# The general path's flag loaded ahead of the store, and its element-wise work moved from VectorE to ScalarE and GpSimd

## The edit

SyncE waits for the flag and loads it before it waits for y and issues the store; the branch follows the issue, and the wait for the store stands inside the general path and once more behind it. VectorE has no part in the general path any more, and so loads no flag and has no branch there. Its work there is done by ScalarE, which copies sums from PSUM to SBUF, and by GpSimd, which multiplies, adds and clips. Both wait for the flag, load it and branch. TensorE's part is as it was.

```diff
@@ -131,6 +131,8 @@
         l0 = sb("l0", [P, 2, GR])
         l1 = sb("l1", [P, GR // Q])
         l2 = sb("l2", [P, GR // Q])
+        again_sb = sb("again_sb", [P, GC])
+        again_head = sb("again_head", [P, 2, GR // Q])
         y_sb = sb("y_sb", [Q, ROWS // Q])
 
         ft = ctx.enter_context(nc.psum_tensor("ft", [P, MIXES, GC], F32))
@@ -174,6 +176,10 @@
         low_maxed = sem("low_maxed")
         low_totalled = sem("low_totalled")
         redo_known = sem("redo_known")
+        again_copied = sem("again_copied")
+        again_mixed = sem("again_mixed")
+        again_clipped = sem("again_clipped")
+        again_layer = sem("again_layer")
         again_landed = [sem(f"again_landed{c}") for c in range(SLOTS)]
         again_used = [sem(f"again_used{c}") for c in range(SLOTS)]
 
@@ -205,12 +211,12 @@
                 sp.dma_start(x_ring[:, HC * a:HC * b],
                              x_last[:, HC * a:HC * b]).then_inc(piece_landed[k], 16)
 
+            sp.wait_ge(redo_known, 1)
+            general = sp.value_load(redo[:, :], min_val=0, max_val=1)
             sp.wait_ge(y_ready, GROUPS)
             sp.dma_start(out, y_sb[:, :]).then_inc(out_stored, 16)
-            sp.wait_ge(redo_known, 1)
-            general = sp.value_load(redo[:, :], min_val=0, max_val=1)
-            sp.wait_ge(out_stored, 16)
             with sp.If(general != 0):
+                sp.wait_ge(out_stored, 16)
                 halves = x_last.rearrange("p (h t n) -> p h t n", h=2, n=HC)
                 for c in range(SLOTS):
                     for a in (0, T // 2):
@@ -245,6 +252,40 @@
             pool.wait_ge(blocks_set, 2 * Q)
             pool.wait_ge(row_landed, 16)
             nc.gpsimd.partition_broadcast(ut[:, :, :].rearrange("p k n -> p (k n)"), row_sb[:, 0:2 * ROWS]).then_inc(ut_spread, 1)
+
+            pool.wait_ge(redo_known, 1)
+            with pool.If(pool.value_load(redo[:, :], min_val=0, max_val=1) != 0):
+
+                raw = again_sb[:, :].rearrange("p (h s r) -> p h s r", h=2, s=2)
+                us, them = (by_side[:, k].rearrange("p (h s r) -> p h s r", h=2, s=2) for k in range(2))
+                both = mixed[:, :].rearrange("p (h s r) -> p h s r", h=2, s=2)
+                for g in range(GROUPS):
+                    pool.wait_ge(again_copied, g + 1)
+                    for h in range(2):
+                        row = GR * g + HR * h
+                        for s in range(2):
+                            nc.gpsimd.tensor_tensor(us[:, h, s], raw[:, h, s], ut[:, 0, row:row + HR],
+                                                    ALU.mult).then_inc(again_mixed, 1)
+                            nc.gpsimd.tensor_tensor(them[:, h, s], raw[:, h, s], ut[:, 1, row:row + HR],
+                                                    ALU.mult).then_inc(again_mixed, 1)
+                    pool.wait_ge(again_mixed, 12 * g + 8)
+                    for h in range(2):
+                        for s in range(2):
+                            nc.gpsimd.tensor_tensor(both[:, h, s], us[:, h, s], them[:, h, 1 - s],
+                                                    ALU.add).then_inc(again_mixed, 1)
+                    pool.wait_ge(again_mixed, 12 * g + 12)
+                    for h in range(2):
+                        for s in range(2):
+                            clipped = nc.gpsimd.tensor_scalar(l0[:, s, HR * h:HR * h + HR], both[:, h, s], 0.0, 1.0,
+                                                              ALU.max, ALU.min)
+                            if h == 1 and s == 1:
+                                clipped.then_inc(l0_ready, 1)
+                            else:
+                                clipped.then_inc(again_clipped, 1)
+                    pool.wait_ge(again_clipped, 3 * (g + 1))
+                    for i, (to, ready) in enumerate(((l1, l1_ready), (l2, l2_ready))):
+                        pool.wait_ge(again_layer, 2 * g + i + 1)
+                        nc.gpsimd.tensor_scalar(to[:, :], again_head[:, i], 0.0, 1.0, ALU.max, ALU.min).then_inc(ready, 1)
 
         @block.scalar
         def _(act):
@@ -274,6 +315,19 @@
                 act.wait_ge(piece_landed[k], 16)
                 act.wait_ge(checked, i - 1)
                 sum_low(k % 2, HC * a, HC * b, low_sums[:, i:i + 1])
+
+            act.wait_ge(redo_known, 1)
+            with act.If(act.value_load(redo[:, :], min_val=0, max_val=1) != 0):
+                act.wait_ge(out_stored, 16)
+                for g in range(GROUPS):
+                    act.wait_ge(again_used[SLOTS - 1], g + 1)
+                    nc.scalar.activation(again_sb[:, :], ft[:, g], ACT.Copy).then_inc(again_copied, 1)
+                    act.wait_ge(h1_done, GROUPS + g + 1)
+                    nc.scalar.activation(again_head[:, 0], head_sums(0), ACT.Copy).then_inc(again_layer, 1)
+                    act.wait_ge(h2_done, GROUPS + g + 1)
+                    nc.scalar.activation(again_head[:, 1], head_sums(1), ACT.Copy).then_inc(again_layer, 1)
+                    act.wait_ge(hy_done, GROUPS + g + 1)
+                    nc.scalar.activation(y_sb[:, GR // Q * g:GR // Q * (g + 1)], head_sums(2), ACT.Copy).then_inc(y_ready, 1)
 
         @block.tensor
         def _(pe):
@@ -484,18 +538,6 @@
             clip_l2(FULL)
             copy_y(FULL, FULL)
 
-            dve.wait_ge(redo_known, 1)
-            general = dve.value_load(redo[:, :], min_val=0, max_val=1)
-            with dve.If(general != 0):
-                dve.wait_ge(out_stored, 16)
-                with dve.Fori(0, GROUPS) as g:
-                    dve.wait_ge(again_used[SLOTS - 1], g + 1)
-                    for i in range(4):
-                        mix(i, g + MIXES, ft[:, g], g * GR, GR)
-                    clip_l1(g + GROUPS)
-                    clip_l2(g + GROUPS)
-                    copy_y(g + GROUPS, g)
-
 
 def kernel(r_us, r_them, r_w_in, r_b_in, L0_rec_W_ft, L0_rec_b_ft, L0_rec_W1, L0_rec_b1, L0_rec_W2, L0_rec_b2,
            L0_rec_Wo, L0_rec_bo):
```

## The program it belongs to

```python
def _L0_rec_ref(us, them, w_in, b_in, W_ft, b_ft, W1, b1, W2, b2, Wo, bo):
    w = w_in @ W_ft + b_ft          # 1024 x 5128 by 5128 x 128
    b = b_in @ W_ft + b_ft
    l0 = us * jnp.concatenate([w, b], axis=1) + them * jnp.concatenate([b, w], axis=1)
    l0 = jnp.clip(l0, 0.0, 1.0)
    l1 = jnp.clip(l0 @ W1 + b1, 0.0, 1.0)     # 256 -> 32
    l2 = jnp.clip(l1 @ W2 + b2, 0.0, 1.0)     # 32 -> 32
    return l2 @ Wo + bo                       # 1024 x 1
```

## The kernel as it stood

| | |
|---|---|
| median of 3 runs | 118.78 us (118.48 to 118.79) |
| profiled execution, its own time | 118.72 us |
| its span in the trace | 116.9 us |
| TensorE busy | 94.1 us (81%) |
| VectorE busy | 79.1 us (68%) |
| ScalarE busy | 78.2 us (67%) |
| GpSimd busy | 4.8 us (4%) |
| DMA, mean over the span | 384 GB/s, 44.85 MB |

### Its profile

The page is one execution under the profiler, slowest core; times in us unless marked ns, Lnnn a source line. Parts: engine busy times, 40 slices in busy tenths (PEclk is TensorE's granted clock), DMA queues, the critical chain, the costliest instruction groups (busy, mean ns, idle before and its releaser), DMA issues.

```text
span 116.9 us, 1566 instructions
## 1 busy us (share of the span) xinstructions
PE 94.1 (81%) x516; PEld 72.1 (62%) x516; DVE 79.1 (68%) x150; ACT 78.2 (67%) x67; POOL 4.8 (4%) x15
## 2 busy tenths in 40 slices
PE   0059256998888894999989697999999999999951
PEld 0045043776555582767568465676689889899940
DVE  1349282999999995562845698366658955597561
ACT  0333061957859583865959669596998887799900
POOL 1266000000000000000000000000000000000000
PEclk9999955589999999999999999999999999999999
DMA  3999999999999999999999999999999999999100
GB/s 67 413 455 398 443 443 437 404 437 432 437 421 415 432 440 421 409 437 437 432 421 415 437 437 432 409 421 412 429 421 421 415 423 418 414 405 364 38 0 10
DMA packets 5135, 44.85 MB, mean 384 GB/s; under 512 B 596, under 2 KB 1000, under 8 KB 1928
## 3 DMA queue, kind: packets, MB, share of 16 engines
q1 hardware_dynamic: 4904, 44.57, 91.2%
q10 hardware_dynamic: 224, 0.19, 0.5%
HBM read 44.75 MB, written 0.00 MB: 383 GB/s over the span
## 4 chain that ended last, share of the span: by engine, by line
DMA 50%; PE 28%; DVE 13%; issue 5%; SPq 2%; ACT 0%; DVEq 0%; ACTq 0%
DMA x_ring<-x_main 50%; PE ft L284 13%; PE ft L285 12%; DVE x_unit L387 7%; DVE w_low L381 2%; SPq L196 1%; PE bc L295 1%; DVE mixed L413 1%; PE bc L305 1%; DVE w_high L380 1%; SPq L195 1%; PE bc L309 1%; DVE by_side L406 1%; PE bc L312 1%; DVE by_side L377 1%
## 5 line engine op out<-in xcount | busy, mean ns | idle before, releaser
L259 ACT ACTIVATE low_copy<-x_ring 128x2048 uint8<-128x2048 uint16 (+7 forms) x33 | 74.9, 2270 | 30.1 <-DMA x_ring<-x_main 27.2
L284 PE MATMUL ft<-x_unit,w_high 128*128 128x512 f32 (+1 forms) x200 | 71.8, 375 | 11.7 <-DVE x_unit L387 11.3
L285 PE MATMUL ft<-x_unit,w_low 128*128 128x512 f32 (+1 forms) x200 | 68.5, 359 | 0.0
L387 DVE CAST x_unit<-x_ring 128x1024 fp32r<-128x1024 f32 (+3 forms) x84 | 53.8, 688 | 21.7 <-DMA x_ring<-x_main 15.3
L284 PEld LDWEIGHTS ft<-x_unit,w_high 128*128 128x128 f32 x200 | 39.2, 196 | 25.0 <-issue 7.8
L285 PEld LDWEIGHTS ft<-x_unit,w_low 128*128 128x128 f32 x200 | 39.4, 197 | 4.5
L292 PE MATMUL ft<-xr_sb,small_sb 32*128 32x512 f32 (+1 forms) x10 | 2.1, 947 | 7.2 <-DMA xr_sb<-x_rem 7.2
L381 DVE TENSOR_TENSOR w_low<-w_sb,by_side 128x512 fp32r<-128x512 f32 x10 | 6.8, 684 | 0.0
L377 DVE TENSOR_SCALAR by_side<-w_sb 128x512 uint32<-128x512 uint32 x10 | 4.2, 419 | 3.3 <-DMA w_sb<-w_main 3.3
L259 ACT ACTIVATION_READ_ACCUMULATOR low_copy<-x_ring 128x1 f32 (+1 forms) x33 | 6.2, 187 | 0.0
L292 PEld LDWEIGHTS ft<-xr_sb,small_sb 32*128 32x128 f32 x10 | 1.2, 312 | 7.3 <-issue 7.1
(11 more groups left out here) (24 smaller groups left out, 15.0 us busy)
## 6 DMA issues: line engine op xcount, KB each, us to landing
x_ring<-x_main SPq DMA_DIRECT2D x13, 2048.0 KB, 21.2
x_ring<-x_last SPq DMA_DIRECT2D x7, 1024.0 KB, 18.5
x_ring<-x_main SPq DMA_DIRECT2D x4, 1024.0 KB, 16.4
w_sb<-w_main SPq DMA_DIRECT2D x1, 2048.0 KB, 10.8
x_ring<-x_last SPq DMA_DIRECT2D x1, 768.0 KB, 19.9
x_ring<-x_last SPq DMA_DIRECT2D x1, 640.0 KB, 20.0
w_sb<-w_main SPq DMA_DIRECT2D x1, 512.0 KB, 4.0
x_ring<-x_last SPq DMA_DIRECT2D x1, 512.0 KB, 20.9
```

The source lines that it names most:

```text
L259: nc.scalar.activation(low_copy[:, buf, 0:b - a], low, ACT.Copy, accum_out=place).then_inc(checked, 1)
L284: nc.tensor.matmul(bank, w_high[:, w0 + t], x[:, t], start=False, stop=False)
L285: mm = nc.tensor.matmul(bank, w_low[:, w0 + t], x[:, t], start=False, stop=stop and t == tiles - 1)
L387: nc.vector.tensor_copy(x_unit[:, buf, 0:b - a], x_ring[:, a:b]).then_inc(converted, 1)
```

## A guess before measuring

The prediction took the serial VectorE and TensorE chain to y's copy, then the last 2.1 us with store and instruction fetches, to bound the end. 118.78 us less about 0.4 for the later fetch gave 118.4, range 117.7 to 119.0.

## Timing with the edit

The kernel needs nearly the same time, 0.26% more.

The change made the kernel slower: 118.94 us (median of 20 runs, 118.70 to 119.32) against 118.68 us before (median of 20, 118.46 to 118.98). The ratio is 1.0026, 95% interval 1.0018 to 1.0034, so about 0.3 us. The profiled execution took 119.08 us, with a span of 117.1 us in the trace.

The account below looks back on a forecast made before the run.

Parts of the forecast that it names:

- the new branches at nothing: At the tail, ScalarE and GpSimd each get a branch, with no cost counted: idle since before the flag is known.
- the two fetches near the end of the trace before: Behind the store, 16 KB at about 116.1 us and 8 KB at about 116.6, read as engines fetching code after jumps.
- a fetch that leaves the end, the later of two: At the kernel's end, the later instruction fetch should go, 0.2 to 0.45 us; TensorE's fetch and the store's landing remain.
- The 0.2 us that SyncE waits for TensorE at the block's end: At the block's end, SyncE was said still to wait 0.2 us for TensorE, which keeps its own branch.
- the 0.4 forecast for the whole change: Whole kernel: 118.78 us less about 0.4 us gives 118.4 us.
- The way to slower that was named, a flag load that holds up the store: Before the store, wait, load and branch taking 1.6 us would move the end 0.4 us back, to 119.2; slower: chance 0.14.

## Afterwards

### Why the prediction was wrong

**The main cause of the slowdown** is GpSimd's jump over its long general path. It sets off an instruction fetch of 8 KB, and that fetch falls just ahead of the output store, which then lands half a microsecond late. In the changed kernel GpSimd branches at 114.1 us, the fetch starts at about 115.5, and the store, of which one of four pieces now comes late, lands 1.8 us after its issue instead of at most 1.3. SyncE waits for that landing and is the last engine to be done. With ScalarE's and GpSimd's part alone, and SyncE's lines as before, the kernel took 119.68 us against 118.93 for the kernel before in the same session. With the whole change, but GpSimd reading the flag only behind the copy of y, it took 118.62 us against 119.01. With the code that is jumped over cut to one operation per engine, and the branch still ahead of the store, it took 118.68 us against 119.01. That the fetch itself holds up the store, and not something else that the same jump does, is inferred: in the seven kernels traced, the two with a fetch ahead of the store have the late landing, and the five without one have not.

**The forecast put the new branches at nothing, because ScalarE and GpSimd had long been idle: this step failed.** It asked only whether these engines could end last. They cannot: they are done at 114.3 and 114.6 us, more than 2 us ahead of the last. But GpSimd's jump over 72 operations costs DMA traffic as well as the engine's own time, and here it fell on the 4 KB that everything waits for, which landed 0.5 us later. The forecast had read the two fetches near the end of the trace before as the work of jumps, and did not ask where the new jumps' fetches would fall.

The Trainium skill, "Runtime: NRT & Kernel Launch", section "Instruction fetch mechanics", says that a taken branch to a page that is not loaded forces a DMA fetch of it before execution can go on. The traces agree that a jump can bring a fetch, and the jump over one operation brought none. They do not show that an engine stands still for it: GpSimd is done at 114.6 us, 0.5 us behind its branch and 0.9 us ahead of the fetch.

**The forecast's gain was a fetch that leaves the end, the later of two, 0.2 to 0.45 us long: this step failed too.** In these traces no engine stands still until such a fetch comes. In the kernel before, the later one starts at about 116.7 us, when VectorE (116.1) and SyncE (116.6) are already done. With SyncE's part alone two fetches of 8 KB still came, both behind the 116.6 us at which SyncE, the last, was done, and the kernel was 0.3 us faster all the same. Nor was VectorE what ended the kernel: taking its branch away moved the time at which it is done from 116.1 to 114.7 us and could by itself bring nothing, because SyncE stood 0.5 us behind it. The 0.2 us that SyncE waits for TensorE at the block's end was read as TensorE being the last to come. TensorE had come at 115.6; the 0.2 us stand in all seven traces, in each of which SyncE itself comes last, so they are the time of the meeting and not of a late TensorE.

**SyncE's branch under the store: this part brought the gain.** Before, SyncE needed 0.5 us from its branch, behind the landing, until it was done; with the branch made while the store is under way it needs less than 0.2 us from the landing. With this part alone the kernel took 118.62 us against 118.93, ratio 0.9973 (0.9958 to 0.9987). That these 0.3 us come near the 0.4 forecast for the whole change is partly luck: the forecast took it from a fetch, and it came from SyncE's own time behind the landing. That the 118.94 us measured lie inside the forecast range of 117.7 to 119.0 is luck as well: this gain makes up for part of a loss that the forecast did not have.

**The way to slower that was named, a flag load that holds up the store, did not happen.** In the changed kernel SyncE's load and its register operations are over by 114.1 us, 0.8 us ahead of the end of the copy of y, and the store is issued 0.03 us behind the copy, as before.

**Shares of the outcome.** SyncE's part brings a ratio of 0.9973, the other engines' part 1.0061; together 1.0034 against 1.0026 measured (1.0018 to 1.0034). TensorE's clock is not needed for the outcome, but its share was not measured. In the trace of the changed kernel it fell to its lower level at 113 us and made the last chain some 0.35 us longer (0.70 + 0.39 against 0.45 + 0.29 us in two steps); that chain had begun 0.24 us earlier, so y came 0.1 us later. The clock falls at other times in other traces, and the kernel with one operation left behind each branch also ran its last layer at the lower level (0.50 from 114 us) and was faster than the kernel before.

**What stays open:** how the fetch makes the store late. The trace does not say which DMA engine carries which packet, so that the fetch and the late piece share one is inferred from the times. The Trainium skill, "DMA: Bandwidth & Descriptors", section "Issuing engines are not separate DMA queues", says that DMAs started by ScalarE, SyncE or GpSimd run on the same 16 DMA engines and interleave, whichever of them started them. The late piece would fit that if it holds for instruction fetches too, which no run here shows. The late piece starts only some 0.1 us later than it would have; in the semaphore records of that trace three pieces have landed by 116.20 us and the late one lands at 116.74, so most of the delay lies behind the start of its transfer, and what makes it was not tried. Nor is it shown whether a jump fetches because the code is long or because of where it lies: ScalarE's jump over 16 operations fetched nothing ahead of the store.

### What to carry to other kernels

Jumping over a long piece of code is not free, even on an idle engine: look for the instruction queues in the DMA view 1.1 to 1.4 us behind each jump, and keep them off any small transfer that the end waits for. Place the jump later, or make the skipped code short; both helped here (a jump well ahead of the store, or a loop instead of an unrolled body, would be other ways; they were not tried). Before taking work off an engine at the end of a kernel, list when each engine is done at the final meeting: only the last one counts, and a wait of 0.2 us there says nothing about who came last.

### What the runs showed of the hardware

- A fetch comes long after the jump that causes it: at 115.5 us for GpSimd's branch at 114.1 in the changed kernel, and for its branch at 114.4 with SyncE's lines put back as before, so 1.1 to 1.4 us behind.
- A jump over one operation on GpSimd fetched nothing and took 0.1 to 0.2 us from the branch until the engine was done (114.5 to 114.6); the one over the unrolled body of 72 operations took 0.5 us (114.1 to 114.6).
- In the two kernels in which an 8 KB fetch starts 0.2 to 0.3 us ahead of the first packet of the 4 KB store, the store landed 1.8 and 1.9 us after its issue, against 1.3 us in the five kernels without such a fetch.
- Loading one integer from SBUF into a register took 0.8 us from start to branch on GpSimd in the changed kernel (113.3 to 114.1 us), and 0.9 us on SyncE in the kernel before (115.2 to 116.1), where the branch also waited for the store. So a flag that is to steer the end has to be known about a microsecond ahead of it.
